# An RWKV and MoE layer: the gated bias and the second residual added by accumulating DMAs, the output products copied out by ScalarE

## The edit

GpSimd's queue adds the gated bias into the input tile with an accumulating DMA from DRAM, one per chunk. For chunks 0 to 5 ScalarE copies the two halves of the down product from PSUM to the new tile `y_sb`, and a second accumulating DMA adds that to the result tile. The next matmuls into `yo` wait for the copies, and the store waits for the DMA. Chunks 6 and 7 keep VectorE's second residual. On VectorE `bias_in` goes for all chunks.

```diff
+ADDED = NC - 2
+        y_sb = sb("y_sb", [P, TT, H])
@@ SyncE, store
-                sp.wait_ge(x2_done, 2 * (c.n + 1))
+                if c.n < ADDED:
+                    sp.wait_ge(x2_added, 16 * (c.n + 1))
+                else:
+                    sp.wait_ge(x2_done, 2 * (c.n + 1 - ADDED))
@@ GpSimd
+            def bias_add(c):
+                pool.wait_ge(norm1.xn_done, TT * (c.n + 1))
+                pool.wait_ge(gates_stored, 16)
+                bias_row = gate_dram[c.batch:c.batch + 1, 2 * H:3 * H].unsqueeze(1)
+                nc.gpsimd.dma_start(x_in[c.n % 3][:, :, :], bias_row.to_broadcast([P, TT, H]), accum_op=ALU.add
+                                    ).then_inc(bias_done, 16)
+            def output_add(c):
+                pool.wait_ge(y_out, KH * (c.n + 1))
+                pool.wait_ge(norm2.xn_done, TT * (c.n + 1))
+                nc.gpsimd.dma_start(x1[c.n % 3][:, :, :], y_sb[:, :, :], accum_op=ALU.add).then_inc(x2_added, 16)
             rstd(norm1, chunk(0))
             rstd(norm1, chunk(1))
+            bias_add(chunk(0))
             for n in range(NC):
                 rstd(norm2, chunk(n))
+                if chunk(n + 1):
+                    bias_add(chunk(n + 1))
                 if chunk(n + 2):
                     rstd(norm1, chunk(n + 2))
+                if 0 <= n - 1 < ADDED:
+                    output_add(chunk(n - 1))
@@ ScalarE
+            def output_out(c, k):
+                if c.n < ADDED:
+                    ac.wait_ge(down_mm, KH * c.n + k + 1)
+                    wait(ac, x2_added, 16 * c.n)
+                    nc.scalar.activation(y_sb[:, 2 * k:2 * k + 2, :], yo[k][:, :].rearrange("p (t h) -> p t h", t=2),
+                                         ACT.Identity).then_inc(y_out, 1)
@@ ScalarE, chunks 4 and 5 (nxt is chunk 5 or 6; the other chunks alike)
                 affine2(cur, 0)
+                output_out(prev, 0)
                 affine2(cur, 1)
                 normalise1(after)
+                output_out(prev, 1)
                 log_weight(nxt, 1)
                 nc.scalar.preload_act_table_set(SILU_SET)
                 tanh_state(nxt, 0)
@@ TensorE, attn
-                        pe.wait_ge(x2_done, 2 * (c.n - 1))
+                        pe.wait_ge(y_out, KH * (c.n - 1))
@@ VectorE
-            def bias_in(c):
-                ve.wait_ge(norm1.xn_done, TT * (c.n + 1))
-                ve.wait_ge(rows_loaded, 16 * (c.batch + 1))
-                x = x_in[c.n % 3]
-                nc.vector.tensor_tensor(x[:, :, :], x[:, :, :],
-                                        gate_rows[c.batch % 2][:, 2:3, :].to_broadcast([P, TT, H]), ALU.add
-                                        ).then_inc(bias_done, 1)
             def residual1(c, k):
                 if k == 0:
-                    ve.wait_ge(bias_done, c.n + 1)
+                    ve.wait_ge(bias_done, 16 * (c.n + 1))
@@ VectorE, chunks 4 and 5 (chunks 0 to 3 and 6 alike)
                 offset(nxt, 0)
-                bias_in(nxt)
                 mix(nxt, 2)
                 scan_weight(nxt, 1)
                 low_part(cur)
-                residual2(prev, 0)
                 offset(nxt, 1)
-                residual2(prev, 1)
```

More of the change, by code:

```diff
@@ L240, in adaln_rwkv_moe @@
         x2_done = sem("x2_done")
+        y_out = sem("y_out")
+        x2_added = sem("x2_added")
         rows_loaded = sem("rows_loaded")
@@ L298, in load_rows @@
                 wait(sp, WoG_done, b - 1)
-                wait(sp, bias_done, 2 * (b - 1))
+                wait(sp, bias_done, 32 * (b - 1))
                 sp.dma_start(gate_rows[b % 2][:, :, :].rearrange("p g h -> p (g h)"),
@@ L316, in _ @@
             for k in range(2):
-                sp.wait_ge(x2_done, 2 * last.n + k + 1)
+                sp.wait_ge(x2_done, 2 * (last.n - ADDED) + k + 1)
                 sp.dma_start(out_chunks[last.n][:, 2 * k:2 * k + 2, :], x1[last.n % 3][:, 2 * k:2 * k + 2, :]
@@ L511, in silu @@
                 nc.scalar.activation(sg[:, e, :], mm[UP_BANK[c.n][2 * e]][:, :], ACT.Silu).then_inc(silu_done, 1)
+            @of_chunk
+            def output_out(c, k):
[4 more added lines that the diff above has]
+                                         ACT.Identity).then_inc(y_out, 1)
             @of_chunk
@@ L653, in _ @@
             affine2(c1, 0)
+            output_out(c0, 0)
             affine2(c1, 1)
+            output_out(c0, 1)
             keep_share(c2, 1)
@@ L682, in _ @@
             state_exponentials(c3, 1)
+            output_out(c1, 0)
             affine2(c2, 1)
+            output_out(c1, 1)
             log_weight(c3, 0)
@@ L723, in _ @@
             affine2(c3, 0)
+            output_out(c2, 0)
             affine2(c3, 1)
             normalise1(c5)
+            output_out(c2, 1)
             log_weight(c4, 1)
@@ L808, in _ @@
             affine2(c6, 0)
+            output_out(c5, 0)
             affine2(c6, 1)
             log_weight(c7, 1)
+            output_out(c5, 1)
             nc.scalar.preload_act_table_set(SILU_SET)
@@ L1023, in down @@
                 if c.n == NC - 1:
-                    pe.wait_ge(x2_done, 2 * c.n - 1 + k)
+                    pe.wait_ge(x2_done, 2 * (c.n - ADDED) - 1 + k)
                 else:
@@ L1426, in bias_in @@
             @of_chunk
-            def bias_in(c):
-                ve.wait_ge(norm1.xn_done, TT * (c.n + 1))
-                ve.wait_ge(rows_loaded, 16 * (c.batch + 1))
-                x = x_in[c.n % 3]
-                nc.vector.tensor_tensor(x[:, :, :], x[:, :, :],
-                                        gate_rows[c.batch % 2][:, 2:3, :].to_broadcast([P, TT, H]), ALU.add
-                                        ).then_inc(bias_done, 1)
-            @of_chunk
             def residual1(c, k):
                 if k == 0:
-                    ve.wait_ge(bias_done, c.n + 1)
+                    ve.wait_ge(bias_done, 16 * (c.n + 1))
                     wait(ve, stored[c.n % 3], 16 * (c.n // 3))
@@ L1670, in _ @@
             out_mean(c0, 1)
-            bias_in(c0)
             out_mean(c0, 2)
@@ L1691, in _ @@
             low_up(1, 1)
-            bias_in(c1)
             offset(c1, 1)
@@ L1732, in _ @@
             low_part(c1)
-            bias_in(c2)
             scan_mean(c2, 1)
             out_mean(c2, 0)
-            residual2(c0, 0)
             out_mean(c2, 1)
-            residual2(c0, 1)
             out_mean(c2, 2)
@@ L1759, in _ @@
             stats1(c4)
-            bias_in(c3)
             scan_weight(c3, 0)
@@ L1768, in _ @@
             down_weight(c2)
-            residual2(c1, 0)
             scan_mean(c3, 0)
-            residual2(c1, 1)
             share_value(c3, 1)
@@ L1800, in _ @@
             offset(c4, 0)
-            bias_in(c4)
             mix(c4, 2)
@@ L1804, in _ @@
             low_part(c3)
-            residual2(c2, 0)
             offset(c4, 1)
-            residual2(c2, 1)
             for n in range(4, 6):
@@ L1882, in _ @@
             offset(c7, 0)
-            bias_in(c7)
             mix(c7, 2)
@@ L1886, in _ @@
             low_part(c6)
-            residual2(c5, 0)
             offset(c7, 1)
-            residual2(c5, 1)
             down_weight(c6)
```

## The program it belongs to

```python
sa, ca, ga, sb, cb, gb = modulation(silu(c) @ wmod)       # ga, gb: kept at least 0.25 from zero
h = layernorm(x) * (1 + ca) + sa
xk, xv, xr = (x_prev + (h - x_prev) * tm for tm in (tmk, tmv, tmr))   # x_prev: h one step earlier
k, v, r = xk @ Wk.T + bk, xv @ Wv.T + bv, xr @ Wr.T + br
wkv = scan over time of (exp(k) weighted mean of v, falling by exp(-exp(time_decay)))
x = x + ga * ((sigmoid(r) * wkv) @ Wo.T + bo)             # first residual; ga * bo is the gated bias
h = layernorm(x) * (1 + cb) + sb
w = softmax of the two largest of (h @ gate_w.T)
y = sum over chosen e of w_e * (silu(h @ Wg_e) * (h @ Wu_e)) @ Wd_e
y = y + (silu(h @ sWg) * (h @ sWu)) @ sWd
out = x + gb * y                                          # second residual
```

## Where the time went without the edit

| what | value |
|---|---|
| time, median of three runs | 373.1 us |
| profiled execution, span | 372.2 us |
| TensorE matmuls busy | 350.1 us, 94% |
| VectorE busy | 313.3 us, 84% |
| ScalarE busy | 267.9 us, 72% |
| GpSimd busy | 43.9 us, 12% |
| share of TensorE in the chain that ended last | 78% |
| share of VectorE and of ScalarE in it | 9% and 7% |
| bytes moved by DMA | 14.86 MB |

### One profiled run, no edit

One profiled execution on the slowest core, in us unless ns is written; L12 is line 12 of the kernel. 1 busy time (PEld: TensorE's weight loads), 2 busy tenths in 40 slices (PEclk: granted clock), 3 DMA queues, 4 the chain that ended last, 5 costly groups with the idle time before them and its releaser, 6 DMA issues.

```text
span 372.2 us, 4542 instructions
## 1 busy us (share of the span) xinstructions
PE 350.1 (94%) x1449; PEld 247.2 (66%) x1449; DVE 313.3 (84%) x617; ACT 267.9 (72%) x439; POOL 43.9 (12%) x75
## 2 busy tenths in 40 slices
PE   4895988999999999999999999999999999989986
PEld 0462534666867786776767686677776686868765
DVE  5887998999998899999899998999799889752541
ACT  3897899876985599749995999769994996241200
POOL 4300051001300230000400140011200100010000
PEclk9998899999999999999999999999999999999999
DMA  7931020000011001300030005000100001001001
GB/s 265 277 124 46 0 99 0 2 1 0 0 59 56 1 2 54 101 2 1 8 108 0 0 2 155 1 0 2 57 0 3 0 2 56 0 0 42 17 0 56
DMA packets 16240, 14.86 MB, mean 40 GB/s; under 512 B 4767, under 2 KB 15193, under 8 KB 16217
## 3 DMA queue, kind: packets, MB, share of 16 engines
q1 hardware_dynamic: 16184, 14.58, 12.9%
q10 hardware_dynamic: 32, 0.01, 0.0%
HBM read 10.38 MB, written 4.21 MB: 39 GB/s over the span
## 4 chain that ended last, share of the span: by engine, by line
PE 78%; DVE 9%; ACT 7%; issue 3%; DMA 1%; POOL 1%; SPq 0%; DVEq 0%; ACTq 0%; POOLq 0%
PE mm L999 28%; PE yo L1030 19%; PE mm L929 16%; PE yo L950 6%; PE tp L849 2%; ACT n_xn L380 2%; DVE mixed L1323 1%; DMA pool_x<-in_L_wmod_dram 1%; PE cb L1011 1%; PE cb L849 1%; DVE n_stats L1308 1%; PE cb L981 1%; PE cb L963 1%; PE cb L961 1%; DVE act L1525 1%
## 5 line engine op out<-in xcount | busy, mean ns | idle before, releaser
L929 PE MATMUL mm<-mixed,WT 128*128 128x512 f32 x192 | 90.9, 610 | 3.7 <-DVE mixed L1323 3.7
L1030 PE MATMUL yo<-WdG,act 128*128 128x256 f32 x320 | 71.8, 380 | 2.0 <-DVE act L1525 2.0
L1030 PEld LDWEIGHTS yo<-WdG,act 128*128 128x128 f32 x320 | 59.6, 190 | 10.7 <-DVE act L1525 3.2
L929 PEld LDWEIGHTS mm<-mixed,WT 128*128 128x128 f32 x192 | 36.8, 196 | 39.1 <-issue 31.6
L999 PE MATMUL mm<-h_h,w_up_h 128*128 128x512 f32 x160 | 52.7, 410 | 0.3 <-ACT sgm L505 0.3
L999 PE MATMUL mm<-h_l,w_up_h 128*128 128x512 f32 x160 | 50.4, 396 | 0.0
L999 PE MATMUL mm<-h_h,w_up_l 128*128 128x512 f32 x160 | 50.2, 395 | 0.0
L352 POOL TENSOR_TENSOR n_ve<-n_mv,small 128x4 f32<-128x4 f32 x16 | 7.4, 460 | 280.6 <-DVE n_mv L1312 280.6
L511 ACT ACTIVATE pool_g<-mm 128x512 f32<-128x512 f32 x40 | 23.4, 588 | 21.3 <-PE mm L999 21.3
L999 PEld LDWEIGHTS mm<-h_h,w_up_l 128*128 128x128 f32 x160 | 30.0, 188 | 7.4
L999 PEld LDWEIGHTS mm<-h_l,w_up_h 128*128 128x128 f32 x160 | 30.0, 188 | 7.3
(11 more groups left out here) (163 smaller groups left out, 559.3 us busy)
## 6 DMA issues: line engine op xcount, KB each, us to landing
x_in<-in_L_attn_x_dram SPq DMA_DIRECT2D x8, 512.0 KB, 5.2
out_dram<-pool_x SPq DMA_DIRECT2D x5, 512.0 KB, 3.2
gate_rows<-gate_dram SPq DMA_DIRECT2D x4, 384.0 KB, 4.7
pool_x<-in_L_wmod_dram SPq DMA_DIRECT2D x2, 512.0 KB, 6.4
out_dram<-x_third SPq DMA_DIRECT2D x2, 512.0 KB, 3.0
pool_x<-in_L_wmod_dram SPq DMA_DIRECT2D x2, 256.0 KB, 4.4
pool_g<-in_L_ffn_Wg_dram SPq DMA_DIRECT2D x2, 256.0 KB, 4.9
pool_g<-in_L_ffn_Wu_dram SPq DMA_DIRECT2D x2, 256.0 KB, 4.2
```

The lines of the kernel that those rows point to most:

```text
L929: last = nc.tensor.matmul(mm[PROJECT_BANK[c.n][j]][:, :], WT[:, w, kc, oc * P:(oc + 1) * P], mixed[:, w, kc, :], start=(kc == 0), stop=(kc ...
L1030: last = nc.tensor.matmul(dst, act[:, e, t * P:(t + 1) * P], WdG[:, e, :], start=(e == 0), stop=(e == NB - 1))
```

## Forecast, written ahead of the run

The prediction took TensorE to bound the kernel where the change acts. It summed 373.1 us, minus 1.0 us gained before 100 us, plus 2.5 us idleness in chunks 3 to 7, to 374.6 us, range 371 to 380 us.

## On the chip

New time over old: 1.0151, so slower.

The changed kernel takes 379.26 us (median of 4 runs, 378.29 to 379.68) against 373.87 us before: a ratio of 1.0151, 95% interval 1.0115 to 1.0188. It is slower by 1.5%, outside the band of 1% that was called likeliest, inside the range.

The account below looks back on a forecast made before the run.

Parts of the forecast that it names:

- the sum: Whole kernel: 373.1 us before, less 1.0 us gained before 100 us, plus 2.5 us TensorE idleness, giving 374.6 us.
- TensorE is saturated in the middle: Between 220 and 260 us TensorE is busy all 40.00 us, so relieving VectorE of about 2.6 us per chunk shortens nothing.
- Only the head gains: Before 100 us, dropping VectorE's bias adds for the first two chunks returns 1 us of TensorE's 2.7 us idle.
- The second copy waits for the down matmuls: On ScalarE it delays the log weight 1.45 us, leaving TensorE 0.3 to 0.8 us idle per chunk, chunks 3 to 7.
- slack of 0.66 us: VectorE's receiving multiply ends at 240.81 us; the attention matmuls needing it begin at 241.47 us.
- the step that read one iteration of the loop: Delay read around 224 us, applied to chunks 3 to 7: 0.3 to 0.8 us TensorE idleness each, some 2.5 us.
- The way to a clearly slower kernel: Late first bias DMA, GpSimd issuing delaying normalisation, ScalarE delay of 1.4 us in five chunks: about 381 us; chance 0.32.

## Review

### Why the prediction missed the size

The forecast was 374.6 us, no change within 1%; the kernel took 379.26 us, 1.5% slower. The main cause of the outcome is one copy in ScalarE's in-order queue. ScalarE's second copy of chunk 1 stood ahead of the normalisation of chunk 4, waited 2.67 us for TensorE's down product, and so made TensorE wait 2.87 us for the normalised tile and then run at clock 0.50 for about 3.4 us. With that copy alone moved behind the normalisation the kernel took 374.44 us: 4.8 us of the 379.26 us.

That 379.26 us still lies inside the range of 371 to 380 us is in part luck, since the sum had at most 0.8 us for the chunk whose attention this copy set back by 4.65 us.

- *TensorE is saturated in the middle, and taking 2.6 us per chunk from VectorE shortens nothing there.* Right. With the bias alone taken from VectorE the kernel took 372.07 us; with the second residual taken from it too, and ScalarE's second copies put where they delay nothing, it took the same, 372.48 us.
- *Only the head gains, about 1 us.* Right in place and somewhat small in size. With the bias part alone the kernel gained 0.38% (0.12% to 0.63%), 1.4 us, and three gaps of TensorE behind VectorE before 95 us shrank by 1.28 us.
- *The second copy waits for the down matmuls and moves the log weight by 1.45 us; 0.3 to 0.8 us remain per chunk for chunks 3 to 7, 2.5 us in all.* The log weight of chunk 5 was delayed by 1.43 us, and chunks 4, 5 and 6 lost about 0.5 us each and chunk 7 lost 1.05 us, together 2.57 us by the starts of attention's matmuls. For chunks 4 to 6 the place was another: the forecast looked at VectorE's receiving multiply with its slack of 0.66 us, while TensorE waited earlier, at the turning of a chunk, for a ScalarE tile of `affine1` that the same queue delivers later. For chunk 7 the place was the forecast one: TensorE waited 0.76 us for the receiving multiply, after a copy that had waited 2.12 us.
- *What failed is the step that read one iteration of the loop and took it for chunk 3 as well.* In the loop over chunks 4 and 5 the normalisation stands ahead of the second copy; in the separately written order for chunk 1's copy the normalisation stands behind the copy, after two log weights and a table load, and the copy waits 2.67 us, not 0.68 us. For chunk 3 the sum had at most 0.8 us, and the trace shows 4.65 us: 3.04 us up to the end of the gap and 1.61 us for the matmuls after it. Without this term, the kernel with that copy moved is at 374.44 us, where the forecast had put the whole change. That match is partly luck: the forecast added 1.5 us to 373.1 us, the median of three runs, and this kernel stands 0.5 us above 373.97 us, the median of 31.
- *The drop of the clock was not in the sum at all.* The trace before showed 1.00 for every stretch from 60 to 330 us, and a gap was priced at its own length. That the 1.61 us are the clock's is read from the granted clock and the lengths of the matmuls; no run held the gap and kept the clock.
- *The way to a clearly slower kernel named the first bias DMA, GpSimd's issuing and the delay of 1.4 us in five chunks.* The time that it gave, 381 us, was close, and two of its three mechanisms did not occur. The first bias DMA was issued at 30.15 us and took 10.0 us, and the first residual began at 44.51 us behind its matmuls. With all accumulating DMAs and their issuing kept and only the copies on VectorE, the kernel took 372.50 us. The third named the right engine: five times 1.4 us are 7.0 us, and the places of ScalarE's second copies cost 4.8 and 2.0 us, 6.8 us together. That the sums agree is luck, since most of the 6.8 us fell on one chunk.

By the medians the result comes apart as -1.9 us for the bias part, +0.4 us for the output DMAs with well placed copies (not to be told from nothing), +2.0 us for the place of the second copies in the later chunks, and +4.8 us for chunk 1's copy.

### What to carry to other kernels

When work moves to another engine's in-order queue, look at each place where it is put, not at one iteration: what does it wait for, when does that end, and which instruction behind it does the bounding engine need next? A copy of 0.6 us can cost its wait, and the gap it makes can cost the clock as well. Put such a copy where that queue waited for the same engine anyway; moving every second copy of this kernel to such a place turned 379.26 us into 372.48 us.

### What was not expected of the hardware

- A gap of 2.87 us in TensorE's work, after more than 40 us without one, was followed by clock 0.50 between 146 and 148 us. The clock was still 1.00 in the gap and fell only as the matmuls had begun again. Gaps of 0.2 to 0.8 us in the same kernel, at 193, 235, 276 and 326 us, and one of 1.68 us at 337 us, left it at 1.00. The Trainium skill, TensorE: Matmul & The Clock Gate, section What's actually happening, has two levels of that clock, 1.2 and 2.4 GHz, chosen by how busy the engine was; the 0.50 and 1.00 here agree.
- Two kinds of accumulating DMA of 512 KB took very different times to land: 9.4 us when the source was one row in DRAM repeated for all partitions and tiles, 4.6 us when it was a tile in SBUF. No idle time of TensorE, VectorE or ScalarE ended with either. The Trainium skill, DMA: Bandwidth & Descriptors, section Anatomy of one DMA, fits DMAs issued by GpSimd with 2.0 us plus the bytes at 436 GB/s, which would be 3.2 us here, as an estimate; both are longer.
